# Gating functions first on ScalarE, another order of the first and last attention units, and 28 unread products on TensorE

## The diff under test

No product that is read changes. On ScalarE the two tanh of the gates, with the wait for their columns, move to the head of the list. On TensorE 28 matmuls of the identity with itself, whose result nobody reads, come between the turning of the input and the first projection; `stay_awake`, which issues them, was there before and is used with 11, 5 and 4 elsewhere. In the lists of all four engines calls of the first units and of units 28 to 31 trade places, and so do some steps of the ranking. Cut to its core:

```diff
@@ TensorE, first units
             turn_input(1)
+            stay_awake(pj_a, 28)
             pe.wait_ge(xq_ready, 4)
             pe.wait_ge(w_ready, 1)
             project_q(0, 0, 0, 0, early_banks[0][0], 0)
...
             stay_awake(pj_a, 11)
-            turn_input(2)
             turn_heads(0, 0, 0, s_bank[0])
             turn_heads(0, 0, 1, s_bank[1])
+            turn_input(2)
...
             scores(0, 0, 0, 1)
-            pe.wait_ge(aff_done, 3)
-            project_kv(1, 0, 1, 1, pj_b, 1)
...
             stay_awake(o_bank, 5)
+            pe.wait_ge(aff_done, 3)
+            project_kv(1, 0, 1, 1, pj_b, 1)
             scores(0, 0, 1, 0)
             scores(0, 0, 1, 1)
+            stay_awake(o_bank, 4)
             pe.wait_ge(v0_split, 1)
             turn_probs(0, 0, 0)
-            stay_awake(o_bank, 4)
@@ TensorE, last units
             turn_probs(28, 1, 0)
-            out_project(G - 2, 0, 3, 27, 1)
-            scores(29, 1, 0, 1)
+            project_q(31, 1, 3, 0)
             turn_heads(30, 2, 0)
             turn_probs(28, 1, 1)
-            project_q(31, 1, 3, 0)
             project_kv(31, 1, 3, 0)
+            turn_heads(30, 2, 1)
+            scores(29, 1, 0, 1)
+            values(28, 0, 1)
+            turn_probs(29, 0, 0)
             scores(29, 1, 1, 0)
...
             scores(29, 1, 1, 1)
+            out_project(G - 2, 0, 3, 27, 1)
...
+            turn_hat(0)
             values(31, 3, 1)
-            turn_hat(0)
             turn_hat(1)
...
             turn_hat(2)
-            rank(0)
             logits(2)
             turn_hat(3)
+            rank(0)
@@ ScalarE
+            act.wait_ge(cols_loaded, 32)
+            act.activation(gate[:, 0:1], col[:, C_SCAL + S_GX:C_SCAL + S_GX + 1], ACT.Tanh).then_inc(gated, 1)
+            act.activation(route.fgate[:], col[:, C_SCAL + S_GF:C_SCAL + S_GF + 1], ACT.Tanh).then_inc(route.f_gated, 1)
             act.wait_ge(consts_ready, 1)
             affine_in(0)
...
-            row_scale(1)
             affine_in(6)
             affine_in(7)
+            row_scale(1)
             affine_in(8)
-            act.wait_ge(cols_loaded, 32)
-            act.activation(gate[:, 0:1], col[:, C_SCAL + S_GX:C_SCAL + S_GX + 1], ACT.Tanh).then_inc(gated, 1)
-            affine_in(9)
-            act.activation(route.fgate[:], col[:, C_SCAL + S_GF:C_SCAL + S_GF + 1], ACT.Tanh).then_inc(route.f_gated, 1)
-            affine_in(10)
             weights_hi(0, 0, 2)
             weights_hi(0, 0, 3)
+            weights_hi(0, 0, 0)
             split_ctx(0)
...
@@ VectorE
+            dve.reciprocal(inv_in[:], col[:, C_INS:C_INS + 8]).then_inc(inverted, 1)
+            dve.reciprocal(inv_smooth[:], col[:, C_SMOOTH:C_SMOOTH + 32]).then_inc(inverted, 1)
...
+            row_normalise(0)
             dve.wait_ge(inverted, 2)
             dve.tensor_scalar(inv_smooth[:], inv_smooth[:], GRID, None, ALU.mult)
-            row_normalise(0)
...
             clip_in(0)
             round_in(0)
+            sum_weights(0, 1)
             clip_in(1)
-            sum_weights(0, 1)
+            sum_weights(0, 0)
+            round_in(1)
             clip_in(2)
-            round_in(1)
-            sum_weights(0, 0)
-            clip_in(3)
-            round_in(2)
...
+            round_in(2)
             weights_lo(0, 0, 2)
             weights_lo(0, 0, 3)
             ctx_rest(0)
             weights_lo(0, 0, 0)
             weights_lo(0, 0, 1)
+            clip_in(3)
             round_in(3)
...
@@ GpSimd
+            row_shift(1)
             widen_in(0)
-            row_shift(1)
             centre_first()
```

More of the change, by code:

```diff
@@ L614, in _ @@
             turn_probs(28, 1, 0)
[L615 to L616 removed]
+            project_q(31, 1, 3, 0)
             turn_heads(30, 2, 0)
             turn_probs(28, 1, 1)
[L619 removed]
             project_kv(31, 1, 3, 0)
+            turn_heads(30, 2, 1)
+            scores(29, 1, 0, 1)
+            values(28, 0, 1)
+            turn_probs(29, 0, 0)
             scores(29, 1, 1, 0)
[L622 to L624 removed]
             scores(29, 1, 1, 1)
+            out_project(G - 2, 0, 3, 27, 1)
+            turn_probs(29, 0, 1)
             project_q(31, 1, 3, 1)
[L627 to L628 removed]
             project_kv(31, 1, 3, 1)
             scores(30, 2, 0, 0)
+            turn_heads(30, 2, 2)
+            turn_probs(29, 1, 0)
             values(29, 1, 0)
[L632 removed]
+            scores(30, 2, 0, 1)
             out_project(G - 1, 1, 0, 28, 0)
[L634 removed]
             turn_probs(29, 1, 1)
             turn_heads(31, 3, 0)
[L637 removed]
+            out_project(G - 1, 1, 0, 28, 1)
             scores(30, 2, 1, 0)
             turn_heads(31, 3, 1)
+            turn_probs(30, 0, 0)
             values(29, 1, 1)
[L641 removed]
+            turn_probs(30, 0, 1)
             turn_heads(31, 3, 2)
[L643 removed]
             scores(30, 2, 1, 1)
@@ L652, in _ @@
             scores(31, 3, 1, 0)
+            turn_probs(31, 0, 0)
             values(30, 2, 1)
-            turn_probs(31, 0, 0)
+            turn_probs(31, 0, 1)
             scores(31, 3, 1, 1)
-            turn_probs(31, 0, 1)
+            turn_probs(31, 1, 0)
             values(31, 3, 0)
-            turn_probs(31, 1, 0)
             out_project(G - 1, 1, 2, 30, 0)
@@ L802, in _ @@
             affine_in(5)
-            row_scale(1)
             affine_in(6)
             affine_in(7)
+            row_scale(1)
             affine_in(8)
-            act.wait_ge(cols_loaded, 32)
-            act.activation(gate[:, 0:1], col[:, C_SCAL + S_GX:C_SCAL + S_GX + 1], ACT.Tanh).then_inc(gated, 1)
-            affine_in(9)
-            act.activation(route.fgate[:], col[:, C_SCAL + S_GF:C_SCAL + S_GF + 1], ACT.Tanh).then_inc(route.f_gated, 1)
-            affine_in(10)
             weights_hi(0, 0, 2)
             weights_hi(0, 0, 3)
+            weights_hi(0, 0, 0)
             split_ctx(0)
+            weights_hi(0, 0, 1)
+            affine_in(9)
+            affine_in(10)
+            split_ctx(1)
             affine_in(11)
-            weights_hi(0, 0, 0)
-            weights_hi(0, 0, 1)
             affine_in(12)
+            act.wait_ge(v0_scaled, 1)
+            act.copy(v0_w[:, 0], v0_raw).then_inc(v0_high, 1)
             affine_in(13)
             affine_in(14)
-            split_ctx(1)
-            act.wait_ge(v0_scaled, 1)
-            act.copy(v0_w[:, 0], v0_raw).then_inc(v0_high, 1)
             affine_in(15)
@@ L827, in _ @@
             square(1)
+            split_ctx(2)
             weights_hi(1, 1, 0)
             square(2)
-            split_ctx(2)
             weights_hi(1, 1, 1)
             affine(0, 0, s_bank[0])
-            affine_in(16)
             act.wait_ge(v0_ready, 1)
             affine(0, 1, s_bank[1])
+            affine_in(16)
             affine_in(17)
+            affine_in(18)
+            weights_hi(1, 1, 2)
+            affine_in(19)
             act.wait_ge(ctx_split, 3)
             affine(0, 2, pj_b)
-            affine_in(18)
-            affine_in(19)
-            weights_hi(1, 1, 2)
             affine_in(20)
@@ L845, in _ @@
             affine_in(21)
+            exps(0, 0, 1)
             affine_in(22)
-            exps(0, 0, 1)
+            affine_in(23)
             copy_v0(0, pt_bank)
-            affine_in(23)
             square(3)
@@ L857, in _ @@
             square_q(2, 0, o_bank)
+            exps(0, 1, 1)
             probs_hi(0, 0, 1)
             square_kv(2, 2, 0, acc_bank)
-            copy_v0(1, s_bank[1])
             affine(1, 0)
@@ L864, in _ @@
             square_q(2, 1)
+            copy_v0(1, s_bank[1])
             square_kv(2, 2, 1)
@@ L924, in _ @@
             exps(29, 0, 0)
+            affine(30, 0)
             probs_hi(28, 1, 1)
-            affine(30, 0)
             square_q(31, 0)
             square_kv(31, 3, 0)
+            act.wait_ge(route.gw_loaded, 32)
+            act.copy(route.before[:], route.table[:, T_BEFORE:T_BEFORE + P]).then_inc(route.tables_cast, 1)
+            affine(30, 1)
             exps(29, 0, 1)
-            exps(29, 1, 0)
             probs_hi(29, 0, 0)
             smooth(G - 1, 28, 1)
-            affine(30, 1)
+            exps(29, 1, 0)
             probs_hi(29, 0, 1)
-            affine(30, 2)
             square_q(31, 1)
@@ L938, in _ @@
             exps(29, 1, 1)
+            affine(30, 2)
+            exps(30, 0, 0)
             probs_hi(29, 1, 0)
-            exps(30, 0, 0)
             smooth(G - 1, 29, 0)
@@ L945, in _ @@
             affine(31, 1)
+            exps(30, 1, 0)
+            probs_hi(30, 0, 0)
+            probs_hi(30, 0, 1)
             smooth(G - 1, 29, 1)
-            probs_hi(30, 0, 0)
-            exps(30, 1, 0)
-            probs_hi(30, 0, 1)
             affine(31, 2)
@@ L953, in _ @@
             smooth(G - 1, 30, 0)
+            exps(31, 0, 0)
             probs_hi(30, 1, 1)
-            exps(31, 0, 0)
             exps(31, 0, 1)
-            smooth(G - 1, 30, 1)
```

(136 more changed lines are left out.)

15 lines of the change are left out of this document (3 added, 12 removed).

## The computation

```python
def attention(h, cond):                        # h = layernorm(x)
    z = ln(h, ln_w, ln_b)
    q  = ln(fp8_linear(z, wq,  wq_scale,  q_in_scale), qln)     # 16 heads
    k  = ln(fp8_linear(z, wk,  wk_scale,  k_in_scale), kln)     # 8 groups
    v  =    fp8_linear(z, wv,  wv_scale,  v_in_scale)
    qx = ln(fp8_linear(z, wqx, wqx_scale, qx_in_scale), qxln)
    kx, vx = split(cond @ w_kv_x.T);  kx = ln(kx, kxln)
    cat = concat(gqa(q, k, v), gqa(qx, kx, vx))                 # softmax attention
    return fp8(cat / proj_smooth) @ wproj.T * (proj_in_scale * proj_w_scale)

def ffn(h):                                    # h = layernorm(x)
    p = softmax(30 * tanh(h @ w_gate / 30));  weights = p * top2_mask(p)
    return sum(silu(h @ w1[e]) * (h @ w3[e]) @ w2[e] * weights[e] for e in range(8))

x = x + tanh(g_xattn) * attention(layernorm(x), ctx)
x = x + tanh(g_ffn) * ffn(layernorm(x))
```

## Where the time went without the edit

| | before |
|---|---|
| time, median of 3 | 690.77 us (689.95 to 691.3) |
| the profiled execution's own time | 690.51 us |
| its span in the profile | 688.6 us |
| TensorE (PE) busy | 641.4 us, 93% |
| VectorE (DVE) busy | 602.5 us, 87% |
| ScalarE (ACT) busy | 550.8 us, 80% |
| GpSimd (POOL) busy | 464.6 us, 67% |
| TensorE's weight loads (PEld) busy | 588.6 us, 85% |

### Its profile

The page is one execution under the profiler, slowest core; times in us unless marked ns, Lnnn a source line. Parts: engine busy times, 40 slices in busy tenths (PEclk is TensorE's granted clock), DMA queues, the critical chain, the costliest instruction groups (busy, mean ns, idle before and its releaser), DMA issues. The chain is left out here.

```text
span 688.6 us, 14974 instructions
## 1 busy us (share of the span) xinstructions
PE 641.4 (93%) x4573; PEld 588.6 (85%) x4574; DVE 602.5 (87%) x1386; ACT 550.8 (80%) x1927; POOL 464.6 (67%) x646
## 2 busy tenths in 40 slices
PE   1779999999999999999999999999998589999995
PEld 0778999999999999999999999999987578888884
DVE  6998899999989999998999999888899888777772
ACT  5898889989988999999899899988885356665671
POOL 4667687687777768867786787688664525565642
PEclk9999999999999999999999999999999789999999
DMA  7202000020020002102010110010079512233222
GB/s 227 62 0 87 7 1 31 3 62 32 1 62 1 32 1 63 32 1 62 1 32 2 56 32 12 29 35 1 1 294 399 171 39 41 54 50 53 50 41 27
DMA packets 35509, 37.72 MB, mean 55 GB/s; under 512 B 2704, under 2 KB 30352, under 8 KB 35440
## 3 DMA queue, kind: packets, MB, share of 16 engines
q1 hardware_dynamic: 31024, 30.84, 13.3%
q0 software_dynamic: 4416, 6.03, 5.2%
HBM read 31.62 MB, written 5.24 MB: 54 GB/s over the span
## 5 line engine op out<-in xcount | busy, mean ns | idle before, releaser
L1518 POOL TENSOR_SCALAR shared<-shared,rsum 128x256 f32<-128x256 f32 x256 | 142.3, 567 | 53.7 <-DVE rsum L1034 48.6
L717 ACT ACTIVATE shared<-s,nmax 128x256 f32<-128x256 f32 x256 | 122.4, 499 | 21.4 <-DVE nmax L1029 20.4
L1512 POOL TENSOR_TENSOR rstd<-rstd,half 128x7 f32<-128x7 f32 (+1 forms) x64 | 87.7, 1370 | 5.3
L1029 DVE TENSOR_REDUCE nmax<-s 128x2 f32<-128x512 f32 x128 | 86.9, 680 | 2.8 <-PE s L380 2.6
L1039 DVE TENSOR_TENSOR pt_lo<-t,pt_hi 128x512 fp32r<-128x512 f32 x124 | 84.2, 679 | 1.9 <-ACT pt_hi L725 0.9
L725 ACT CAST pt_hi<-t 128x512 fp32r<-128x512 f32 x124 | 74.1, 598 | 9.6 <-PE t L395 7.1
L733 ACT ACTIVATE shared<-route_bank,head_w 128x512 f32<-128x512 f32 (+1 forms) x124 | 81.6, 690 | 0.0
L336 PE MATMUL pj_a<-w_ring,xq 128*128 128x256 f32 x488 | 72.1, 291 | 7.9 <-POOL xq L1594 7.9
L380 PE MATMUL s<-qk_hi 128*128 128x256 f32 x256 | 77.5, 303 | 2.0 <-DVE qk_lo L1024 1.9
L1024 DVE TENSOR_TENSOR qk_lo<-shared,qk_hi 128x512 fp32r<-128x512 f32 x96 | 78.4, 816 | 1.1
L2072 DVE TENSOR_TENSOR w_lo<-expert_w,w_hi 128x1024 fp32r<-128x1024 f32 x46 | 56.3, 1225 | 23.7 <-ACT w_hi L1964 23.3
(11 more groups left out here) (281 smaller groups left out, 1951.8 us busy)
## 6 DMA issues: line engine op xcount, KB each, us to landing
expert_w<-in_w SPq DMA_DIRECT2D x24, 512.0 KB, 9.0
spare<-in_wT SPq DMA_DIRECT2D x19, 256.0 KB, 3.0
wp_raw<-in_wpT SPq DMA_DIRECT2D x16, 256.0 KB, 2.9
spare<-in_wkvT SPq DMA_DIRECT2D x16, 128.0 KB, 3.1
spare<-in_wT SPq DMA_DIRECT2D x9, 128.0 KB, 3.2
spare<-in_x SPq DMA_DIRECT2D x1, 1024.0 KB, 5.9
x_hat<-acc SPq DMA_DIRECT2D x1, 1024.0 KB, 4.6
out<-spare SPq DMA_DIRECT2D x1, 1024.0 KB, 8.5
```

What stands on the lines that cost most here:

```text
L717: e = act.activation(probs[:, st, h * S:(h + 1) * S], s_bank[st][:, h * S:(h + 1) * S], ACT.Exp, bias=nmax[:, st, h:h + 1], accum_out=psum ...
L1029: dve.tensor_reduce(nmax[:, st, :], s_bank[st][:].rearrange("p (h t) -> p h t", h=2), AX, ALU.max, negate=True).then_inc(max_done, 1)
L1512: pool.tensor_tensor(rstd[:, st, c], rstd[:, st, c], half[:, c], ALU.pow).then_inc(rstd_ready, 1)
L1518: m = pool.tensor_scalar(probs[:, st, c], probs[:, st, c], rsum[:, st, h:h + 1], 1.0, ALU.mult, ALU.mult)
```

## Timing with the edit

The kernel now needs 0.75% less time.

| | before | after |
|---|---|---|
| time, median | 691.02 us (4 runs) | 685.57 us (4 runs, 684.73 to 686.32) |
| ratio of the times | | 0.9925, 95% interval 0.9913 to 0.9937 |
| span of the profiled execution | 688.6 us | 682.9 us |
| TensorE busy | 641.4 us | 645.1 us |
| VectorE busy | 602.5 us | 599.4 us |

The account below looks back on a forecast made before the run. The prediction took the start to be bound by a relay of ScalarE, VectorE and GpSimd in which TensorE waits; 690.8 less 2.0 us (start) and 0.9 us (last units) gave 687.9 us, range 684.3 to 691.0.

Parts of the forecast that it names:

- 2.0 us for the start: Start of the kernel: earlier relay and faster first three tiles, counted together as 2 us that reach the end.
- 0.9 us for the last units: Last units, VectorE nearly full: the new order brings unit 31's projections forward, ahead of that stretch; counted as 0.9 us.
- The table load: ScalarE's 1.28 us function table load at the start: with tanh first it runs ahead of the first transposes, saving about 1.3 us.
- the relay: Start: ScalarE, VectorE and GpSimd quantise the first rows and weights in turn while TensorE waits; first projection at 22.13 us.
- The pace of TensorE: First three tiles: unread products bring the fast pace, 2 us less; VectorE, nearly full from 30 to 50 us, passes on part.
- the forecast of 6.7 us at the fast pace: TensorE's wait before the first projection: 28 unread products need about 6.7 us at the fast pace, twice that at the slow.
- the warning that they can end after the operands are there: Before the first projection: the unread products can outlast the wait for operands and take part of the gain back.
- The way to slower: Start: unread products stay slow, hold the first projection some 3 us beyond 22.13 us, last units win nothing: about 693 us; slower 0.12.

## Review

### Why the prediction was right in its direction and missed the main cause

The prediction was 687.9 us (684.3 to 691.0) and faster; measured were 685.57 us. The sum of two terms, 2.0 us for the start and 0.9 us for the last units, came to 2.9 us where 5.2 us were won. That the range held the result is in part luck, for the largest part of the gain stands in neither term.

**The table load, said to start the relay about 1.3 us earlier: right.** With the tanh put back behind the ninth scaling the first projection moved from 20.80 to 22.21 us and the ratio to the kernel before rose from 0.9925 to 0.9942, about 1.2 us; the intervals overlap, but in the traces 1.2 us stand at VectorE's first normalisation, at the first score product and still at the end of the repeated units. The load itself took 1.28 us in both kernels. ScalarE: Activation LUTs of the Trainium skill, section "What ACT_TABLE_LOAD costs", gives about 1283 ns for the load instruction; the trace agrees with 1.28 us.

**The pace of TensorE, said to save about 2 us on the first three tiles of which VectorE passes on a part: the saving was there, its worth was not.** Without the 28 unread products, and with all else changed, the first eight matmuls took 2.08 instead of 1.19 us and the third tile began at 26.65 instead of 26.02 us, but the ratio was 0.9911 against 0.9925: nothing lost. VectorE began its first normalisation at 28.29 us without the products and at 27.96 us with them, and the first score product was 0.40 us apart: what released that normalisation was not TensorE but GpSimd's factor `rstd` (there at 28.26 and 27.92 us), which stands in GpSimd's list behind the widening of the inputs. The 28 products took 7.44 us; the forecast of 6.7 us at the fast pace and twice that at the slow one holds, and so does the warning that they can end after the operands are there: GpSimd's last operand was there at 20.11 us, the first projection started at 20.80, and without the products at 20.58 us.

**The step that failed: the 2.0 us for the start contained nothing for the order of the first units, which made most of the gain.** With the first units put back into the old order, and the tanh, the products and the last units left as changed, the ratio rose from 0.9925 to 0.9976, about 3.5 of the 5.2 us (intervals 0.9913 to 0.9937 and 0.9964 to 0.9989). The prediction treated the rows of the start as a relay to the first projection. The path goes on behind it: VectorE sums, centres and splits the first weights; only then can the second group's weights be loaded over them; VectorE has to sum those before it comes to its first normalisation, on which the heads and the first scores wait. The new order lets VectorE sum both halves of the first weights before it rounds the later inputs, and puts the step of v0 (the low part of a set of value weights, 0.41 us) ahead of the sum over the second weights. In the traces the second load goes out at 18.90 us instead of 20.01 with the old order, VectorE waits 0.32 instead of 2.46 us for it, and its first normalisation starts at 27.96 instead of 30.10 us. Of these 2.14 us, 1.41 are a longer landing of the load in that one execution. Between the normalisation and the first score product the new order takes another 1.50 us (8.74 instead of 10.24): 0.96 us of it because four centring operations of VectorE no longer run beside a long GpSimd operation, 0.33 us because the step of v0 is gone from there.

**That the order of VectorE's list is the cause was shown from both sides; how the gain divides was not.** With the first units in the old order and only this part of VectorE's list in the new one, the ratio came back from 0.9976 to 0.9927 (0.9910 to 0.9943). With the changed kernel untouched but for a wait that sends the second load out at 22.70 instead of 18.90 us, it rose to 0.9966 (0.9952 to 0.9980), about 2.8 us: a delay of the load reaches the end. But that delay is larger than the 1.11 us of the old order, and in the changed kernel the load is no longer the last condition, since VectorE waits 0.47 us for GpSimd's `rstd` when it is done with the weights. What of the 3.5 us is the earlier load, what the centring beside GpSimd and what the moved v0 step was not separated in repeated times.

**The last units, counted as 0.9 us: right in size as far as the runs tell, the reason not tested.** With their old order the ratio rose to 0.9940, about 1.0 us, with an interval (0.9919 to 0.9961) that overlaps that of the changed kernel; the two traces show 1.75 us between a late turn of `k_next`, at 480.12 us before and 475.82 after, and the first product of the experts. The longest wait there, 1.8 us of TensorE for VectorE's low part of the turned probabilities, is gone in the changed kernel. Whether it was unit 31's projections, which the prediction named, or another of the many swaps was not tried.

**The way to slower, products at the slow pace throughout that hold the first projection 3 us beyond its old start, did not come about.** They took 0.8 us more than the fast pace would give and held the first projection by about 0.6 us in the trace, not beyond the 22.13 us of the kernel before. (By the prediction's own rows the slow products, 13.4 us from 12.9 us on, would have ended about 4 us beyond it, not 3.) The four parts of the change (order of the first units, tanh, last units, products), undone one by one, add up to 0.0069 (3.5 + 1.2 + 1.0 - 1.0 us for the products, whose interval holds zero), the whole is 0.0075; within the intervals they add.

### What to carry to other kernels

In a start-up that several engines share, look for loads that wait for a buffer to be read out: the work that frees the buffer goes first in its engine's list, and work that needs neither goes into the flight of the load. An engine that is busy 9.8 of 10 us can still be the one whose order matters; ask which of its items others, and the next DMA, wait for. Unread products that brought TensorE to its fast pace won nothing here, where its next waits were for other engines; look for those waits in the timeline before adding such products. When a wait is gone, see what the engine waits for next: here VectorE's wait for the load (2.46 us with the old order) gave way to one for GpSimd (0.47 us), and a load half a microsecond earlier still would have won nothing there.

### What the runs showed of the hardware that was not expected

The same load does not always land in the same time. From the issue of its last part to VectorE's first sum over it, 3.62 us passed in the changed kernel (20.85 to 24.47), 4.11 in the kernel that differs from it in the last units alone (20.93 to 25.04) and 3.98 in the kernel before, but 5.03 with the first units in the old order (21.96 to 26.99) and 5.44 with VectorE's first part new (20.72 to 26.16). The rate of the DMA engines over the stretch from 24 to 27.2 us (40 slices) with the old order shows a thin tail behind the bulk:

```profile
GB/s 237 211 250 269 256 205 218 230 230 218 154 115 64 51 0 0 13 0 13 13 0 13 13 13 13 0 26 26 26 13 26 0 0 0 0 0 0 0 0 0
```

More than a microsecond goes by with 0 to 26 GB/s. Such a tail stands in the profiled executions of both kernels that have the longer landing, and makes their first normalisation later than it has to be; the ratios come from repeated times. Whether the tail belongs to these two kernels or to these two executions is open, with one trace of each.

One of VectorE's operations of the form of `centre_weights`, 128x128 with a median of 0.34 us, lasted 1.30 us when GpSimd worked at the same time. From the timeline of the kernel before:

```profile
33.30 1.35 POOL L1559 TENSOR_TENSOR wp_ring<-wp_raw,wp_ring 128x512 fp32r<-128x512 f32 x1
33.43 1.30 DVE L1115 TENSOR_SCALAR spare<-spare,w_mean,w_scale 128x128 f32<-128x128 f32 x1
```

SBUF — State Buffer of the Trainium skill, section "SBUF: two separate sides", says that a GpSimd instruction and a VectorE instruction that needs the port pair shared with GpSimd (one in a two-port mode, or, against a GpSimd reader, one with two inputs in SBUF) exclude each other, and that the later one waits for the whole of the earlier. The two rows, which end at 34.65 and 34.73 us, agree; in which mode the VectorE operation ran no row shows. Not every GpSimd operation did this: in the changed kernel the four operations of 30.40 us took 1.11 us together while GpSimd's step of 128x7 for `rstd` ran from 29.81 to 31.30 us. With the old order of VectorE's first part the long pair met (the four took 2.08 us in the kernel before and 2.07 with the first units in the old order), with the new one it did not (1.11 and 1.12 us). No run here changed that overlap alone.

The slow pace of the first products is not a lowered granted clock in the profile: in the kernel before the eight matmuls at 22.13 us took 2.08 us, against 1.12 us later, and the granted clock of the window from 22 to 24 us reads 1.00. A lowered granted clock stands elsewhere, in the last units of every kernel here (0.50 to 0.64 from 540 to 550 us); in the changed kernel it reads 0.80 from 535 to 540 us, after 15 us with TensorE busy 3.66 to 4.36 us in each 5, and 0.50 from 540 to 545 us, where TensorE was busy 0.38 us.
